# A DLRM tower with a two-layer CIN: gathers spaced by fills, tiles 1 to 3 prepared at other steps, the last tile's layer 1 in two halves

## The chip, the cores and the metric

The kernel runs on the 8 cores of one Trainium2 chip. Each core computes 256 of the 2048 samples, with the same program. The time is the device time of the slowest core in microseconds (us). Before the change it is 234.64 us, the median of 3 runs (231.22 to 235.36).

## The reference, cut to what matters

For every sample, 39 table rows of 16 numbers are fetched by index; this is `e` with shape (samples, F = 39, D = 16). Two CIN layers follow, then a small perceptron:

```python
def _cin_layer(h, h0, W, b):
    z = einsum('bhd,bmd->bhmd', h, h0)          # all products of a row of h and a row of h0
    z = z.reshape(z.shape[0], -1, z.shape[-1])
    return relu(einsum('oc,bcd->bod', W, z) + b[None, :, None])

y0 = _cin_layer(e, e, W0, b0)                   # 128 outputs
y1 = _cin_layer(y0[:, :64], e, W1, b1)          # 64 * 39 products, 128 outputs
z = sum over d of concat(y0[:, 64:], y1)        # 192 features
h = concat(z, dense_ctx)                        # 208
h = relu(h @ W_top1 + b_top1); h = relu(h @ W_top2 + b_top2); y = h @ W_top3
```

Nearly all the arithmetic is in the two `einsum`s with W0 and W1, in f32.

## The kernel before, in words

**Tiles.** A core's 256 samples are cut into 9 tiles: tiles 0 and 1 of 16 samples (256 columns, since a column is one sample at one d), tiles 2 to 8 of 32 samples (512 columns). Layer 0 of a tile has 4 steps (`S0`), layer 1 has 10 (`S1`). A step is one VectorE instruction that writes a product buffer `z` of up to two chunks of 128 rows (`pair_products`, line 785), and the TensorE products of those chunks with their weights (`products`, line 479). A f32 matmul of a chunk stands in the trace as two MATMUL records. There are 8 `z` buffers, so VectorE can be at most 8 steps ahead of TensorE. TensorE issues the products of a step two steps late (`LAG`).

**Order.** The order is written by hand. Stage t runs the layer 1 steps of tile t, and between them the 4 layer 0 steps of tile t + 1: after 6 layer 1 steps (`ORDER`), after 8 for t = 3 (`LATE_ORDER`); the last stage has layer 1 alone (`LAST_ORDER`). All five engines walk through this one order with semaphores between them.

**Preparing a tile.** POOL gathers the rows of a tile with indirect DMAs (line 426), 5 each for tiles 0 and 1, 10 for each later tile, 80 in all. For tiles 0 to 3 the rows are then split into three bf16 parts: VectorE takes the remainders (`rests`, lines 805 and 809), ScalarE rounds (`round_part`, line 616), VectorE transposes them into `ep` (`transpose_parts`, lines 826 or 819, and for tiles 0 and 1 a fold of two halves, lines 829 and 832). TensorE replicates `ep` over the partitions with selection matrices: `replicate_base` (lines 456, 457) makes the tile's base, which ScalarE copies to SBUF (`base_out`, line 632) and which goes to DRAM and back as rotated copies; `replicate` (line 466) makes one step's operand in PSUM. The table `PREPARE` says after which step of which stage the three pieces (rests, transpose, base) stand for each tile. From tile 4 on VectorE transposes the gathered rows directly (`turn`, line 794), and everything goes by way of DRAM (`copy_turned`).

**Outputs.** After the last layer 0 step of a tile ScalarE writes y0 (`layer0_out`, lines 658 to 667), for which the first layer 1 step of the tile waits; after the last layer 1 step it writes the relu of layer 1 (`layer1_out`, line 674). VectorE sums over d (`sum_over_d`, line 838; `last_sum`, line 849). TensorE then runs the perceptron's last part: products that need no layer 1 (`first_of`, line 501, and line 496), two filler matmuls (`keep_up`, line 529), and, once the last features are there, line 543 and what follows.

**Pace of the gathers.** Line 420 and line 422 hold each gather from the eleventh on until a certain step's products, or its `z`, are made. The weights of layer 1 beyond the first six chunks are loaded once the gathers of tile 1 have landed (line 373).

Of the kernel before, what the change touches and what calls it, by code (L numbers as in the profile page):

```python
# [5 lines left out]
B, F, D = B_ALL // CORES, 39, 16  # L6
# [54 lines left out]
def cols(t):  # L61
    return D * WIDTHS[t]


# [26 lines left out]


def chunks(layer, i):
    return [c for c in (2 * i, 2 * i + 1) if c < (C1 if layer else C0)]


def slots_of(layer, i):
    j = STEPS1[i][0] if layer else i
    return [s for s in (2 * j, 2 * j + 1) if s < (SLOTS if layer else C0)]
# [10 lines left out]
def steps_of(t):  # L110
    return LAST_ORDER if t == NT - 1 else LATE_ORDER if t == 3 else ORDER


def schedule():
# [3 lines left out]
    return order  # L118


def paces():

    steps = schedule()
    return [n for n in range(S0, len(steps)) if WIDTHS[steps[n][0]] == BT or n % 3 < 2]

# [32 lines left out]
def dlrm_cin_program(nc, dense_t, ids, first_row, tables, w0_a, w0_b, b0, w1_all, b1, wt1, bt1, wt2, bt2, wt3, bt2_row,  # L158
# [10 lines left out]
    with ctx:  # L169
# [35 lines left out]
        wide_rows = sb("wide_rows", [128, 2, 32 * D], f32)  # L205
        turned = sb("turned", [128, COLS], f32)
        rest1 = sb("rest1", [128, D, PER_GROUP], f32)
        rest2 = sb("rest2", [128, D, PER_GROUP], f32)
# [55 lines left out]
        mlp_in = sem("mlp_in")  # L264
        zeroed = sem("zeroed")
        blanked = sem("blanked")
        gathered = [sem(f"gathered{t}") for t in range(NT)]
# [143 lines left out]
        @block.gpsimd  # L411
        def _(pool):
            pace = paces()
            pool.wait_ge(idx_made, 1)
            for t in range(NT):
                for j in range(GATHERS[t]):
                    at = GATHER_AT[t] + j
                    k = at - AT_ONCE
                    if 0 <= k < S0:
                        pool.wait_ge(w_done, k + 1)  # L420
                    elif k >= S0:
                        pool.wait_ge(z_made, pace[k - S0] + 1)
                    if j == 0 and t >= DIRECT + 2:

                        pool.wait_ge(ep_made, t - 1)
                    pool.indirect_dma_start(row_of(t, j), None, tables,  # L426
                                            bass.IndirectOffsetOnAxis(ap=idx[:, at:at + 1], axis=0))\
                        .then_inc(gathered[t], 16)

        @block.tensor  # L430
        def _(pe):
# [37 lines left out]
            def products(n):  # L469
                t, layer, i = order[n]  # L470
                fresh = layer == 0 or t >= len(accs[1])
                first_step, final = i == 0, i == (S1 if layer else S0) - 1
                if first_step and t and fresh:

                    pe.wait_ge(y1_out if layer else y0_out, t - 1 if layer else 3 * t)
# [59 lines left out]
            def last_run():  # L535
# [64 lines left out]
        def _(act):  # L600
# [69 lines left out]
            def layer1_out(t):  # L670
                act.wait_ge(w_done, number[(t, 1, S1 - 1)] + 1)
                if t >= 2:
                    act.wait_ge(feat_made, t - 1)
                nc.scalar.activation(relus[:, t % 2, 0, 0:cols(t)], acc(1, t)[:, 0:cols(t)], ACT.Relu, bias=bias1[:, :])\  # L674
                    .then_inc(y1_out, 1)

# [79 lines left out]
        def _(dve):  # L756
            waited = set()

            def pair_products(n):
                t, layer, i = order[n]  # L760
                w, c = len(chunks(layer, i)), cols(t)
                if i == 0:
                    if layer:
                        dve.wait_ge(y0_out, 3 * t + 2)
                    elif t < DIRECT:
                        dve.wait_ge(base_made, t + 1)
                if layer and STEPS1[i] == (0, 1):

                    dve.wait_ge(y0_swapped, 4 * (t + 1))
# [11 lines left out]
                if n >= NZ:  # L781

                    dve.wait_ge(w_done, n - NZ + 1)
                factor = y2[:, t % 2, STEPS1[i][1], 0:c] if layer else bent_of(t)
                nc.vector.tensor_tensor(z[:, n % NZ, 0:w, 0:c], operand,  # L785
# [25 lines left out]
            def transpose_parts(t):  # L811
# [11 lines left out]
                if halves > 1:  # L823

                    dve.wait_ge(base_done, 1)
                nc.vector.transpose(wide[:, :], all_parts).then_inc(wide_made, 1)
                of_group = wide[:, :].rearrange("p (d g b) -> p d g b", d=D, g=2)
                dve.wait_ge(wide_made, halves)
# [12 lines left out]

            def last_sum(layer):
                if layer:
                    dve.wait_ge(y1_out, NT)
                    src, to = relus[:, (NT - 1) % 2, 0, 0:cols(NT - 1)], feats[:, 0, STARTS[NT - 1]:B]
                else:
                    dve.wait_ge(y0_out, 3 * NT)
                    src, to = relus[H1:128, (NT - 1) % 2, 1, 0:cols(NT - 1)], feats[H1:128, 1, STARTS[NT - 1]:B]
                nc.vector.tensor_reduce(to, src.rearrange("p (d b) -> p b d", d=D), mybir.AxisListType.X, ALU.add)\  # L849
                    .then_inc(feat1_last if layer else feat0_last, 1)  # L850

# [11 lines left out]
            dve.wait_ge(consts_in, 16 * CONSTS)  # L863
            transpose_parts(0)
            for n in range(S0):
                pair_products(n)
                if n == 0:
                    nc.vector.tensor_tensor(w0s[:, 2:C0, :], w0s[:, 2:C0, :], w0q[:, 2:C0, :], ALU.add)\
                        .then_inc(w0_sum, 1)
            n = S0  # L870
            for t in range(NT):
# [4 lines left out]
                for p in range(len(steps_of(t))):  # L876
# [4 lines left out]
                    for k in prepared_in(t, p, 1):  # L881
                        transpose_parts(k)
                    if t == 1 and p in (10, 11):
                        nc.vector.memset(wide_rows[:, p % 2, PER_GROUP * D:32 * D], 0.0).then_inc(widened, 1)
                    if t and p == SUM_AT:
                        sum_over_d(t - 1)
                    if t == NT - 1 and p == 3:
                        last_sum(0)
            last_sum(1)
            dve.wait_ge(mlp_in, 16 * MLPS)  # L890
# [96 lines left out]
```

## Time and profile before

| | before |
|---|---|
| median of 3 runs | 234.64 us (231.22 to 235.36) |
| the profiled execution's own time | 234.42 us |
| its span (first to last instruction, slowest core, core 7) | 232.6 us |
| spans of cores 0 to 3 | 223.7 to 225.1 us |
| spans of cores 4 to 7 | 227.6 to 232.6 us |
| busy share of the span: TensorE, VectorE, ScalarE, POOL | 91%, 68%, 25%, 41% |

The profiled execution took 1.8 us more than its span. Times in the rows are counted from the start of a core's span. A row of a timeline that has a bracket tells how long the engine was idle before it, and what ended that.

### The profile page before, as it was taken

What the parts mean: (1) busy time and instruction counts of PE and PEld (TensorE: products, weight loads), DVE (VectorE), ACT (ScalarE), POOL (GpSimd) and SP (SyncE); (2) the same over time, 40 slices, a digit from 0 to 9 for tenths busy, and PEclk for the clock granted to TensorE, in tenths of its full rate; (3) what the DMA queues carried; (4) which work ended last, traced back from release to release, by engine and by line L of the source; (5) the groups of instructions that cost most, each with busy time, mean ns of one, the idle gap of its engine ahead of it and who ended that gap; (6) DMA issues with size and microseconds to landing.
All of it is one profiled execution on the core that took longest, in us unless ns stands there. A gap on an engine that the chain in (4) does not pass through costs nothing.

```text
span 232.6 us, 1928 instructions; the slowest of 8 cores (223.7 to 232.6 us)
## 1 busy us (share of the span) xinstructions
PE 211.0 (91%) x613; PEld 106.2 (46%) x613; DVE 158.0 (68%) x171; ACT 57.6 (25%) x101; POOL 96.0 (41%) x84
## 2 busy tenths in 40 slices
PE   0268799869799999999999999999999999999996
PEld 0125578635444444444444444444444663444454
DVE  4038449457766989693998999299929964199412
ACT  2021606212810080006302600260026210360011
POOL 3753557737475588875888884000000000000000
PEclk9997999999999999999999999999999999999999
DMA  6615054019929939948977996896796000000000
GB/s 139 165 24 159 6 120 109 6 27 205 209 32 193 216 52 214 222 94 164 221 152 127 222 211 177 155 216 152 141 221 134 3 0 0 0 0 0 3 0 0
DMA packets 12486, 26.12 MB, mean 112 GB/s; under 512 B 5151, under 2 KB 7512, under 8 KB 11836
## 3 DMA queue, kind: packets, MB, share of 16 engines
q1 hardware_dynamic: 8278, 23.80, 46.1%
q0 software_dynamic: 2560, 0.66, 4.1%
q10 hardware_dynamic: 1638, 1.53, 2.4%
q8 instruction: 5, 0.08, 0.2%
q14 instruction: 5, 0.04, 0.1%
HBM read 24.82 MB, written 1.16 MB: 112 GB/s over the span
## 4 chain that ended last, share of the span: by engine, by line
PE 81%; DVE 5%; another core or an unknown queue 4%; ACT 3%; issue 3%; POOL 2%; DMA 1%; DVEq 0%; ACTq 0%
PE ps L479 74%; PE ps L466 2%; DVE z L785 2%; POOL rows L426 2%; DMA rows<-tables,idx 1%; ACT y L658 1%; PE ps L517 1%; ACT y L662 1%; PE ps L501 1%; PE ps L550 1%; ACT parts L616 1%; PE ps L510 0%; ACT rots L632 0%; PE ps L543 0%
## 5 line engine op out<-in xcount | busy, mean ns | idle before, releaser
L479 PE MATMUL ps<-z,w1s 128*128 128x512 f32 (+1 forms) x360 | 140.8, 545 | 1.7 <-DVE z L785 1.7
L785 DVE TENSOR_TENSOR z<-rots,y 128x1024 f32<-128x1024 f32 (+1 forms) x80 | 88.1, 1150 | 28.0 <-ACT y L658 21.9
L479 PEld LDWEIGHTS ps<-z,w1s 128*128 128x128 f32 x360 | 67.9, 190 | 69.1 <-issue 63.4
L426 POOL DMA_INDIRECT wide_rows<-tables,idx x50 | 66.3, 1327 | 22.7 <-issue 14.7
L479 PE MATMUL ps<-z,w0s 128*128 128x512 f32 (+1 forms) x126 | 52.6, 560 | 0.0
L426 POOL DMA_INDIRECT rows<-tables,idx x30 | 29.5, 983 | 23.5 <-DVE z L785 7.1
L658 ACT ACTIVATE y<-ps,bias 64x512 f32<-64x512 f32 (+1 forms) x18 | 11.4, 635 | 110.5 <-PE ps L479 71.1
L479 PEld LDWEIGHTS ps<-z,w0s 128*128 128x128 f32 x126 | 24.3, 198 | 23.1 <-issue 21.1
L785 DVE TENSOR_TENSOR z<-ps,rots 128x512 f32<-128x512 f32 (+2 forms) x16 | 13.3, 855 | 16.1 <-ACT rots L632 4.6
L662 ACT ACTIVATE y<-ps,bias 32x512 f32<-32x512 f32 (+1 forms) x36 | 22.8, 633 | 0.9
L785 DVE TENSOR_TENSOR z<-rots 128x1024 f32<-128x1024 f32 (+1 forms) x20 | 20.7, 1086 | 2.3 <-DMA rots<-copies 2.1
L466 PE MATMUL ps<-ep,sels 128*128 128x256 bf16 (+1 forms) x38 | 9.3, 322 | 6.5 <-DVE z L785 3.3
L533 PE MATMUL ps<-top1b 128*128 128x512 bf16 x13 | 4.7, 525 | 9.9 <-DMA selb<-sel_bent 9.9
L838 DVE TENSOR_REDUCE feats<-relus 128x64 f32<-128x1024 f32 (+1 forms) x8 | 13.5, 1689 | 0.0
L674 ACT ACTIVATE relus<-ps,bias 128x512 f32<-128x512 f32 (+1 forms) x9 | 5.8, 642 | 16.0 <-PE ps L479 14.7
L466 PEld LDWEIGHTS ps<-ep,sels 128*128 128x128 bf16 x38 | 3.3, 101 | 13.0 <-DVE z L785 5.4
L785 DVE TENSOR_TENSOR z<-ps,y 128x512 f32<-128x512 f32 x10 | 6.3, 686 | 3.5 <-ACT y L658 2.4
L849 DVE TENSOR_REDUCE feats<-relus 64x32 f32<-64x512 f32 (+1 forms) x2 | 2.1, 1034 | 8.3 <-ACT relus L674 8.3
L533 PEld LDWEIGHTS ps<-top1b 128*128 128x128 bf16 x13 | 1.6, 128 | 12.2 <-issue 12.0
L805 DVE TENSOR_TENSOR rest<-rows 128x80 f32<-128x80 f32 (+1 forms) x4 | 1.5, 367 | 8.1 <-DMA rows<-tables,idx 8.1
L667 ACT ACTIVATE relus<-ps,bias 64x512 f32<-64x512 f32 (+1 forms) x9 | 5.7, 637 | 0.2
L794 DVE STREAM_TRANSPOSE turned<-wide_rows 128x512 f32<-128x512 f32 x5 | 5.2, 1039 | 0.0
(55 smaller groups left out, 48.8 us busy)
## 6 DMA issues: line engine op xcount, KB each, us to landing
rots<-copies SPq DMA_DIRECT2D x64, 192.0 KB
rots<-copies SPq DMA_DIRECT2D x20, 256.0 KB
rots<-copies SPq DMA_DIRECT2D x12, 96.0 KB
rots<-copies SPq DMA_DIRECT2D x15, 64.0 KB
w1s<-w_all SPq DMA_DIRECT2D x1, 896.0 KB, 4.7
wide_rows<-tables,idx POOLq DMA_INDIRECT x50
copies<-turned ACTq DMA_DIRECT2D x15, 40.0 KB
top<-wt SPq DMA_DIRECT2D x1, 512.0 KB
```

The source lines that it names most:

```text
L426: pool.indirect_dma_start(row_of(t, j), None, tables, bass.IndirectOffsetOnAxis(ap=idx[:, at:at + 1], axis=0))\
L466: last = nc.tensor.matmul(to[:, c, 0:cols(t)], sels[:, s, :], ep_of(t), start=True, stop=True)
L479: last = nc.tensor.matmul(acc(layer, t)[:, 0:cols(t)], weights, z[:, n % NZ, c, 0:cols(t)], start=first_step and c == 0, stop=final and c ...
L501: nc.tensor.matmul(to, top1b[:, ms], feats[:, 1, lo:hi], start=True, stop=False)
L533: nc.tensor.matmul(acc(0, 0), blanks[:, 0:128], blanks[:, 0:512], start=True, stop=True)
L658: nc.scalar.activation(y2[half, t % 2, 0, 0:w], acc(0, t)[0:H1, 0:w], ACT.Relu, bias=bias0[0:H1, :])\
L662: nc.scalar.activation(y2[to, t % 2, 1, 0:w], acc(0, t)[by, 0:w], ACT.Relu, bias=bias0[by, :])\
L667: nc.scalar.activation(relus[H1:128, t % 2, 1, 0:w], acc(0, t)[H1:128, 0:w], ACT.Relu, bias=bias0[H1:128, :]).then_inc(y0_out, 1)
L674: nc.scalar.activation(relus[:, t % 2, 0, 0:cols(t)], acc(1, t)[:, 0:cols(t)], ACT.Relu, bias=bias1[:, :])\
L785: nc.vector.tensor_tensor(z[:, n % NZ, 0:w, 0:c], operand, factor.unsqueeze(1).to_broadcast([128, w, c]), ALU.mult).then_inc(z_made, 1)
L794: nc.vector.transpose(turned[:, :], wide_rows[:, t % 2, :].rearrange("p (j d) -> p d j", d=D))\
L838: nc.vector.tensor_reduce(feats[:, :, STARTS[t]:STARTS[t + 1]], relus[:, t % 2, :, 0:cols(t)].rearrange("p l (d b) -> p l b d", d=D), mybi ...
```

## The change

Six edits:

1. **Gathers.** The waits on the steps go. From the sixth gather on, each has a POOL memset of a scratch tile `strip` of 128 x 256 f32 ahead of it, and waits for it.
2. **Tiles 1 to 3 at other places.** Tile 1: its fold stands after step 1 of stage 0 and no longer before step 0, its base after step 3 and no longer after step 1. Tiles 2 and 3: rests one step later, transpose of tile 2 two steps later and of tile 3 one, base one later.
3. **Order of stage 1.** Layer 0 of tile 2 stands after 7 layer 1 steps of tile 1, not after 6 (`SECOND_ORDER`).
4. **ScalarE.** The relu of layer 1 of tile 0 stands before `prepare(2)`, no longer behind it.
5. **Layer 1 of tile 8 in two halves of 16 samples**, ten steps each: 20 steps of 256 columns. Each half has an accumulator of its own.
6. **Its end.** Relu and sum over d are made for each half; the first half's relu no longer waits for the second's products.

```diff
-LAST_ORDER = [(1, i) for i in range(S1)]
+SECOND_ORDER = [(1, i) for i in range(7)] + [(0, i) for i in range(S0)] + [(1, i) for i in range(7, S1)]
+LAST_ORDER = [(1, i) for i in range(2 * S1)]
...
-PREPARE = {1: ((0, -1), (0, -1), (0, 1)), 2: ((1, 1), (1, 2), (1, 4)), 3: ((2, 0), (2, 1), (2, 2)),
+PREPARE = {1: ((0, -1), (0, -1), (0, 3)), 2: ((1, 2), (1, 4), (1, 5)), 3: ((2, 1), (2, 2), (2, 3)),
            4: ((2, 10), None, None), 5: ((3, 9), None, None), 6: ((4, 6), None, None)}
...
-AT_ONCE = GATHER_AT[2]
+FOLD_AT = (0, 1)
+AT_ONCE, STRIP = GATHERS[0], 256
...
+def halved(t, layer):
+    return layer == 1 and t == NT - 1
+def step_cols(t, layer):
+    return cols(t) // 2 if halved(t, layer) else cols(t)
...
-                    k = at - AT_ONCE
-                    if 0 <= k < S0:
-                        pool.wait_ge(w_done, k + 1)
-                    elif k >= S0:
-                        pool.wait_ge(z_made, pace[k - S0] + 1)
+                    if at >= AT_ONCE:
+                        nc.gpsimd.memset(strip[:, :], 0.0).then_inc(strip_cleared, 1)
+                        pool.wait_ge(strip_cleared, at - AT_ONCE + 1)
...
+                half, i = divmod(i, S1)
...
-                    last = nc.tensor.matmul(acc(layer, t)[:, 0:cols(t)], weights, z[:, n % NZ, c, 0:cols(t)],
+                    last = nc.tensor.matmul(acc(layer, t + half)[:, 0:w], weights, z[:, n % NZ, c, 0:w],
...
-                pe.wait_ge(feat1_last, 1)
+                pe.wait_ge(feat1_last, 2)
...
+                w = step_cols(t, 1)
+                for half in range(2 if halved(t, 1) else 1):
+                    act.wait_ge(w_done, number[(t, 1, S1 - 1 + S1 * half)] + 1)
+                    nc.scalar.activation(relus[:, t % 2, 0, half * w:(half + 1) * w], acc(1, t + half)[:, 0:w],
+                                         ACT.Relu, bias=bias1[:, :]).then_inc(y1_out, 1)
...
+            layer1_out(0)
             prepare(2)
-            layer1_out(0)
...
+                if halved(t, layer):
+                    mine = slice(i // S1 * HALF, (i // S1 + 1) * HALF)
+                    nc.vector.tensor_tensor(
+                        z[:, n % NZ, 0:w, 0:c // 2].rearrange("p k (d b) -> p k d b", d=D),
+                        operand.rearrange("p k (d b) -> p k d b", d=D)[:, :, :, mine],
+                        factor.rearrange("p (d b) -> p d b", d=D)[:, :, mine].unsqueeze(1)
+                        .to_broadcast([128, w, D, HALF]), ALU.mult).then_inc(z_made, 1)
+                    return
...
+                    if (t, p) == FOLD_AT:
+                        fold_halves(1)
...
-            last_sum(1)
+            for half in range(2):
+                last_sum1(half)
```

What POOL issues, from its start. `rows` and `wide_rows` are the gathers' targets. Before:

```order
L976 MEMSET const-uint8-127 128x1
L411 UNCONDITIONAL_BRANCH
L426 DMA rows<-tables,idx 128x16 x30
L426 DMA wide_rows<-tables,idx 128x16 x50
L169 UNCONDITIONAL_BRANCH
```

And now, of the 75 pairs the first three:

```order
L425 UNCONDITIONAL_BRANCH
L438 DMA rows<-tables,idx 128x16 x5
L433 MEMSET strip 128x256
L438 DMA rows<-tables,idx 128x16
L433 MEMSET strip 128x256
L438 DMA rows<-tables,idx 128x16
L433 MEMSET strip 128x256
```

Only the first five gathers, those of tile 0, still stand back to back; no gather waits for another engine up to tile 5, and from tile 6 on only the first of a tile does (for `ep_made`), as before.

TensorE at the start of stage 2, with the base of tile 3 (`selb` and `sels` on `ep`, 512 columns). Before:

```order
L479 MATMUL ps<-z,w1s 128x512 [waits z_made,y1_out]
L479 MATMUL ps<-z,w1s 128x512
L456 MATMUL ps<-ep,selb 128x512 [waits ep_made,z_made]
L457 MATMUL ps<-ep,sels 128x512
L479 MATMUL ps<-z,w1s 128x512 [waits z_made]
L479 MATMUL ps<-z,w1s 128x512
```

And now:

```order
L493 MATMUL ps<-z,w1s 128x512 [waits z_made,y1_out]
L493 MATMUL ps<-z,w1s 128x512
L493 MATMUL ps<-z,w1s 128x512 [waits z_made]
L493 MATMUL ps<-z,w1s 128x512
L468 MATMUL ps<-ep,selb 128x512 [waits ep_made,z_made]
L469 MATMUL ps<-ep,sels 128x512
```

The products of one more step (two chunks) stand ahead of the base of tile 3.

VectorE at the same place (stage 2, steps 0 to 2; `rest` is tile 3's). Before:

```order
L785 TENSOR_TENSOR z<-rots,y 128x1024 [waits w_done,rots_in1_0,y0_out]
L805 TENSOR_TENSOR rest<-rows 128x160 [waits part1_made,gathered3]
L809 TENSOR_TENSOR rest<-rest 128x160 [waits parts_made,rest1_made]
L785 TENSOR_TENSOR z<-rots,y 128x1024 [waits w_done]
L819 STREAM_TRANSPOSE ep<-parts 128x512 [waits rep_done,base_done,parts_made]
```

And now:

```order
L810 TENSOR_TENSOR z<-rots,y 128x1024 [waits w_done,rots_in1_0,y0_out]
L810 TENSOR_TENSOR z<-rots,y 128x1024 [waits w_done]
L830 TENSOR_TENSOR rest<-rows 128x160 [waits part1_made,gathered3]
L834 TENSOR_TENSOR rest<-rest 128x160 [waits parts_made,rest1_made]
L810 TENSOR_TENSOR z<-rots,y 128x1024 [waits w_done,y0_swapped]
L844 STREAM_TRANSPOSE ep<-parts 128x512 [waits rep_done,base_done,parts_made]
```

The rests stand behind one more step, and the transpose with them.

## Rows read from the trace of the kernel before

**Rows 1.** Spans and granted TensorE clock of all cores; two of the eight.

```profile
core 0: 225.1 us, clock 1.000
...
core 7: 232.6 us, clock 0.993
```

**Rows 2.** Chain of waits, core 7: start us, length us, what.

```profile
14.21 3.42 another core or an unknown queue
...
41.51 5.94 another core or an unknown queue
...
75.87 105.58 PE ps L479 x246
...
198.45 26.80 PE ps L479 x62
225.25 0.86 PE ps L501 x8
226.12 0.60 PE ps L496 x2
226.71 0.54 PE ps L529 x2
```

**Rows 3.** Timeline of TensorE, core 7: start us, us, engine, line, names, count, [idle before].

```profile
37.03 6.21 PE L479 MATMUL ps<-z,w1s 128*128 128x256 f32 x28
...
56.51 5.33 PE L479 MATMUL ps<-z,w1s 128*128 128x256 f32 x20
63.47 0.38 PE L456 MATMUL ps<-ep,selb 128*128 128x512 bf16 x1 [1.63 <-DVE ep L819]
```

**Rows 4.** Timeline of VectorE, core 7.

```profile
1.46 0.48 DVE L853 MEMSET parts<- 128x512 uint32 x1
...
2.04 0.27 DVE L855 MEMSET feats<- 128x256 f32 x1
...
20.59 0.29 DVE L805 TENSOR_TENSOR rest<-rows 128x80 f32<-128x80 f32 x1
...
39.64 0.44 DVE L805 TENSOR_TENSOR rest<-rows 128x160 f32<-128x160 f32 x1
...
59.33 0.43 DVE L805 TENSOR_TENSOR rest<-rows 128x160 f32<-128x160 f32 x1
...
62.61 0.71 DVE L819 STREAM_TRANSPOSE ep<-parts 128x512 bf16<-128x512 bf16 x1 [1.36 <-ACT parts L616]
```

**Rows 5.** Timeline of ScalarE, core 7.

```profile
24.52 0.96 ACT L658 ACTIVATE y<-ps,bias 64x256 f32<-64x256 f32 x2 [2.98 <-PE ps L479]
...
62.03 0.55 ACT L616 ACTIVATE parts<-rest 128x160 bf16<-128x160 bf16 x2
```

**Rows 6.** Timeline of POOL, core 7: the last constant, gathers 5 and 80.

```profile
0.33 0.12 POOL L976 MEMSET const-uint8-127<- 128x1 uint8 x1
...
8.76 0.95 POOL L426 DMA_INDIRECT rows<-tables,idx  x1 [0.27 <-issue]
...
141.45 0.94 POOL L426 DMA_INDIRECT wide_rows<-tables,idx  x1 [0.27 <-issue]
```

**Rows 7.** Page, part 5: the gathers of rows into the wide buffers.

```profile
L426 POOL DMA_INDIRECT wide_rows<-tables,idx x50 | 66.3, 1327 | 22.7 <-issue 14.7
```

**Rows 8.** The gathers into the wide buffers on core 0: issue to landing.

```profile
DMA to landing us min/median/max: 2.9/6.0/9.5
```

**Rows 9.** Timeline of VectorE, core 7, the transpose of tile 8 and the step behind it.

```profile
157.38 1.04 DVE L794 STREAM_TRANSPOSE turned<-wide_rows 128x512 f32<-128x512 f32 x1
158.34 1.19 DVE L785 TENSOR_TENSOR z<-rots,y 128x1024 f32<-128x1024 f32 x1
```

**Rows 10.** Busy us and TensorE clock in a stretch after an idle one, core 7.

```profile
20.00:24.00 4.00, 4.00 (x14) 2.97 (x14) 2.61 (x7) 0.62 (x2) 1.89 (x2) 0.57 0.36 122
```

**Rows 11.** Timeline of VectorE, core 7, the end.

```profile
226.01 1.02 DVE L849 TENSOR_REDUCE feats<-relus 128x32 f32<-128x512 f32 x1 [8.30 <-ACT relus L674]
```

**Rows 12.** VectorE groups by shape, core 7, 0 to 80 us: 256 columns, two slots.

```profile
L785 DVE TENSOR_TENSOR z<-rots,y 128x512 f32<-128x512 f32 x10 | 6.4, 668 | 0.0
```

More of the change, by code:

```diff
@@ L90, with step1 @@
 assert all(bent(p + k) == (bent(p) + k) % F for p, n in BENT_PIECES for k in range(n))
+def step1(i):
+    return STEPS1[i % S1]
 def chunks(layer, i):
+    i = i % S1 if layer else i
     return [c for c in (2 * i, 2 * i + 1) if c < (C1 if layer else C0)]
 def slots_of(layer, i):
-    j = STEPS1[i][0] if layer else i
+    j = step1(i)[0] if layer else i
     return [s for s in (2 * j, 2 * j + 1) if s < (SLOTS if layer else C0)]
@@ L110, in steps_of @@
 def steps_of(t):
-    return LAST_ORDER if t == NT - 1 else LATE_ORDER if t == 3 else ORDER
+    return LAST_ORDER if t == NT - 1 else LATE_ORDER if t == 3 else SECOND_ORDER if t == 1 else ORDER
 def schedule():
@@ L118, in schedule @@
     return order
-def paces():
-    steps = schedule()
-    return [n for n in range(S0, len(steps)) if WIDTHS[steps[n][0]] == BT or n % 3 < 2]
 def in_psum(t, layer, i):
@@ L206, in dlrm_cin_program @@
         turned = sb("turned", [128, COLS], f32)
+        strip = sb("strip", [128, STRIP], f32)
         rest1 = sb("rest1", [128, D, PER_GROUP], f32)
@@ L265, in dlrm_cin_program @@
         zeroed = sem("zeroed")
+        strip_cleared = sem("strip_cleared")
         blanked = sem("blanked")
@@ L412, in _ @@
         def _(pool):
-            pace = paces()
             pool.wait_ge(idx_made, 1)
@@ L471, in products @@
                 fresh = layer == 0 or t >= len(accs[1])
+                half, i = divmod(i, S1)
                 first_step, final = i == 0, i == (S1 if layer else S0) - 1
+                w = step_cols(t, layer)
                 if first_step and t and fresh:
-                    pe.wait_ge(y1_out if layer else y0_out, t - 1 if layer else 3 * t)
+                    pe.wait_ge(y1_out if layer else y0_out, t + half - 1 if layer else 3 * t)
                 pe.wait_ge(z_made, n + 1)
@@ L766, in pair_products @@
                         dve.wait_ge(base_made, t + 1)
-                if layer and STEPS1[i] == (0, 1):
+                if layer and i < S1 and STEPS1[i] == (0, 1):
                     dve.wait_ge(y0_swapped, 4 * (t + 1))
@@ L783, in pair_products @@
                     dve.wait_ge(w_done, n - NZ + 1)
-                factor = y2[:, t % 2, STEPS1[i][1], 0:c] if layer else bent_of(t)
+                factor = y2[:, t % 2, step1(i)[1], 0:c] if layer else bent_of(t)
+                if halved(t, layer):
[6 more added lines that the diff above has]
+                    return
                 nc.vector.tensor_tensor(z[:, n % NZ, 0:w, 0:c], operand,
@@ L826, in transpose_parts, with fold_halves @@
                 nc.vector.transpose(wide[:, :], all_parts).then_inc(wide_made, 1)
+            def fold_halves(t):
+                halves = sum(w == HALF for w in WIDTHS[:t + 1])
                 of_group = wide[:, :].rearrange("p (d g b) -> p d g b", d=D, g=2)
@@ L840, in sum_over_d, with last_sum0, last_sum1 @@
                                         mybir.AxisListType.X, ALU.add).then_inc(feat_made, 1)
[L842 to L850, printed above, removed]
+            def last_sum0():
+                dve.wait_ge(y0_out, 3 * NT)
+                nc.vector.tensor_reduce(feats[H1:128, 1, STARTS[NT - 1]:B],
+                                        relus[H1:128, (NT - 1) % 2, 1, 0:cols(NT - 1)].rearrange("p (d b) -> p b d", d=D),
+                                        mybir.AxisListType.X, ALU.add).then_inc(feat0_last, 1)
+            def last_sum1(half):
+                w, at = step_cols(NT - 1, 1), STARTS[NT - 1] + HALF * half
+                dve.wait_ge(y1_out, NT + half)
+                src = relus[:, (NT - 1) % 2, 0, half * w:(half + 1) * w]
+                nc.vector.tensor_reduce(feats[:, 0, at:at + HALF], src.rearrange("p (d b) -> p b d", d=D),
+                                        mybir.AxisListType.X, ALU.add).then_inc(feat1_last, 1)
             nc.vector.memset(top1b[:, :], 0.0).then_inc(blanked, 1)
@@ L864, in _ @@
             transpose_parts(0)
+            fold_halves(0)
             for n in range(S0):
@@ L887, in _ @@
                     if t == NT - 1 and p == 3:
-                        last_sum(0)
-            last_sum(1)
+                        last_sum0()
+            for half in range(2):
+                last_sum1(half)
             dve.wait_ge(mlp_in, 16 * MLPS)
```

3 lines of the change are left out of this document (removed).

## The prediction, made before the changed kernel ran

> **What bounds the kernel now.** I first read the spans of all cores [rows 1]: core 0 takes 225.1 us, core 7 takes 232.6 us, and the slowest core is the time. So I work on core 7. Then the chain of waits [rows 2], followed backwards: from 75.87 us on it is TensorE without a break, 246 matmuls in 105.58 us (0.429 us each at 512 columns), later 62 in 26.80 us, and at the very end the perceptron's pieces. Nothing there waits for another engine, so what can be won lies before 75.87 us or after 225.25 us. Two pieces of the chain before it have no releaser that the trace shows (3.42 us at 14.21, 5.94 us at 41.51); core 0, with the same program, has neither. Third, TensorE's timeline [rows 3]: a hole of 1.63 us before the base of tile 3, ended by VectorE's transpose. Last, the timelines of VectorE, ScalarE and POOL around the places that the change touches.
>
> **The change, part by part.**
>
> *Base of tile 3.* The products before the hole end at 56.51 + 5.33 = 61.84 us, and the base starts at 63.47 us [rows 3]. The transpose waited 1.36 us for ScalarE [rows 4], whose last rounding ended at 62.03 + 0.55 = 62.58 us [rows 5]; the roundings stand behind tile 2's layer 0 outputs, so their time does not depend on when VectorE makes the rests (59.33 us [rows 4]; about 60.6 us when one step of 1.2 us goes first, still before 61.7 us). The transpose thus still ends near 63.3 us. TensorE now has one more step before the base, 4 x 0.429 = 1.72 us [rows 2], and runs until 63.56 us. The hole goes: **-1.63 us**. What would be late next is the base's copy by ScalarE, and layer 0 of tile 3 starts four steps later, so nothing.
>
> *Base of tile 1.* Before, its two bf16 matmuls lay in an idle time of TensorE (it waited for the layer 0 outputs, 24.52 us [rows 5]). Now they stand behind the first layer 1 products. The nearest row is the tile 3 base, 0.38 us for one matmul of 512 columns [rows 3]; these have 256: I take **+0.2 us** (0 to 0.4). The fold moves in VectorE's order to a place where it waited for the swapped outputs anyway: 0.
>
> *Tile 2, stage 1's order, ScalarE's swap.* TensorE has 28 matmuls without a break there, in 6.21 us [rows 3], and the distance from the base to its first user stays one step. I take 0, with 0.5 us either way, since core 7's unexplained 5.94 us lies here.
>
> *Halves of tile 8.* Layer 1's 40 matmuls of 0.429 us = 17.2 us become 80 of 256 columns. The 28 of that width in 6.21 us [rows 3] give 0.222 us each, half of 0.429 us gives 0.215 us: 17.2 to 17.7 us. The 6.21 us hold the end of the last one, so I lean to the lower bound: **+0.1 us** (0 to 0.5). VectorE makes 20 steps at 0.668 us [rows 12] = 13.4 us, and its sums over d cover three times 512 columns in that stretch, at 1.02 us each [rows 11]: 16.5 us against TensorE's 17.2 us, with a head start. It keeps ahead. If the strided halves ran at half that rate, 1.3 us, VectorE would need 29 us and, with some 5 us of head start, the end would come some 7 us later; I hold that for unlikely, because this step reads as many elements as the one of rows 12, in runs of 16.
>
> *The end.* After the last product TensorE runs 0.86 + 0.60 + 0.54 = 2.00 us of other matmuls, until 227.25 us, before it needs the features [rows 2]. They were ready at 226.01 + 1.02 = 227.03 us [rows 11]. The halved relu and sum make them ready earlier, but TensorE's own 2.00 us stays: 0 (at most -0.1).
>
> *The gathers.* 75 memsets of 128 x 256 f32 on POOL, with a wait for each. The trace has none of that size on POOL. From below: POOL's small constants take 0.12 us [rows 6]. VectorE's memset of the same shape takes 0.27 us, one of twice the columns 0.48 us [rows 4]. From above: 0.48 us plus one more issue gap of 0.27 us [rows 6] = 0.75 us. I take m = 0.45 us (0.27 plus part of a gap), nearest to the row of the same shape. By the Trainium skill, page "GPSIMD Engine Reference", section on elementwise cost, a simple loop takes 1.03 to 1.8 cycles per element at 1.2 GHz; as an estimate that is 0.22 to 0.38 us for 256 elements, before dispatch, and the sum would stay the same.
>
> With a spacing of 0.95 + 0.27 = 1.22 us before [rows 6], tile 0 ends at 9.71 us as before. Tile 1: 9.71 + 5 x (1.22 + 0.45) = 18.1 us, plus 2.0 us until its rows have landed (the least from issue, 2.9 us [rows 8], less the 0.95 us of the issue) = 20.1 us; core 7's VectorE took them at 20.59 us [rows 4]. The layer 1 weights, loaded behind these rows, come as much later; their first user is the fourth layer 1 step, well behind the outputs of 24.52 us [rows 5]. Hidden here; core 0 may lose a little, which it can afford by 7.5 us. Tile 2: 9.71 + 15 x 1.67 + 2.0 = 36.8 us, needed at 39.64 us. Tile 3: 53.5 us, needed after 59.33 us [rows 4]. The later gathers took 1.33 us each [rows 7], so 1.60 us with the gap, plus m. Tile 8 ends at 9.71 + 25 x 1.67 + 50 x 2.05 = 154.0 us instead of 142.4 us [rows 6]; it lands about 6.0 us after issue (up to 9.5) [rows 8], so near 158.7 us. Its transpose stood at 157.38 us [rows 9]. TensorE needs the step behind it after 208 more matmuls from 75.87 us: 165.1 us; less 1.19 us for the step and 1.04 us for the transpose [rows 9] it may start as late as 162.9 us, or 161.6 us once 1.3 us are won. Hidden, with 3 us to spare: 0.
>
> The later gathers are long where VectorE multiplies two SBUF operands, 1.33 us in the mean against 0.95 us [rows 6, 7]. By the Trainium skill, page "SBUF — State Buffer", section "Who interferes with whom", such a VectorE instruction blocks a POOL one that reads SBUF, and not one that only writes; by that the memsets are not stretched, which no row here can show.
>
> **The sum:** -1.63 + 0.2 + 0.1 = -1.3 us. The profiled execution took 234.42 us, which is 0.2 us below the median of 234.64 us; so **233.1 us**.
>
> **The rivals.**
>
> *A, slower: the gathers' rate becomes the bound.* Tile 8 lands at 9.71 + 25 x (1.22 + m) + 50 x (1.60 + m) + 4.7 = 124.9 + 75 m. It decides from the point where that passes 161.6 us: m = 0.49 us. Beyond it VectorE stands at a transpose, `z` runs out and TensorE waits; each 0.1 us of m costs 7.5 us. At m = 0.60 us: 233.1 + 8.3 = 241.4 us. It is worse than 2% from m = 0.57 us. Before that it is 233 to 239 us. For it: the margin is only 0.04 us per gather, and a wait can undo the overlap of issuing. Against: the row of the same shape takes 0.27 us, and a hole needs the long landing too. A TensorE hole costs twice: after core 7's idle at 15 to 18 us its clock was 0.57 in the mean over the next 4 us, thus partly at 1.2 GHz [rows 10].
>
> *B, faster: the unexplained waits go.* 3.42 and 5.94 us of core 7's chain have no visible releaser [rows 2] and core 0 has none of them. If other places and another rhythm of POOL's DMAs let the second die's cores run like core 0: 225.1 + 1.8 (the time's excess over the span) - 1.3 = 225.6 us; half of it, 229.4 us. For: they stand at the very places that are moved. Against: nothing ties them to the gathers, and the runs of before vary by 4 us.
>
> *C, nothing is won.* ScalarE's roundings wait for rests that now come later, or the hole moves one step on: 234.4 to 235.5 us.
>
> **How the numbers follow.** Forecast 0.50 (231.5 to 234.4 us), A 0.27, B 0.13, C 0.10. 2% of 234.64 us, about what a measurement of this kernel can tell from no change, is 4.7 us. Faster than 229.9 us: B alone, 0.12. Slower than 239.3 us: the part of A with m over 0.57 us, 0.18. Within: 0.70. The range goes from 229.5 us (half of B) to 239.0 us (A up to m = 0.57 us, and strided halves in part); outside are about 0.1 on each side.
>
> **What would show it.** Right: no idle time before the base of tile 3, an unbroken TensorE chain from there, POOL spacing near 1.7 us early and 2.0 us late, the last gather near 154 us, the chain's end still through the filler matmuls. Wrong: a POOL spacing over 2.1 us, VectorE idle for gathered rows at the transposes of tiles 5 to 8, TensorE holes after 76 us, half-steps on VectorE over 0.9 us, or a slowest core whose unexplained waits have gone or grown.

## The result and the profile after

The changed kernel takes **232.16 us**, the median of 20 runs (230.69 us the fastest), against 233.78 us for the kernel before in 20 runs beside it. The ratio is 0.9933 with a 95% interval from 0.9911 to 0.9955: 0.7% faster. The prediction was 233.1 us; its size and sign came out, but by other causes than its steps. The profiled execution took 231.63 us. Ratios leave out executions over 1.5% above the fastest of their kernel; among them are single ones of 255 to 270 us (one of the 20 here, 270.03 us), in which some cores of one die had a granted clock of 0.82 to 0.95.

The spans of the cores show that another thing happened than was forecast. The view lists span and granted TensorE clock:

```profile
core 1: 229.8 us, clock 0.993
...
core 4: 226.7 us, clock 1.000
...
core 7: 229.5 us, clock 0.993
die 0 (median of its cores): 229.1 us, clock 0.993
die 1 (median of its cores): 227.9 us, clock 0.993
```

Before:

```profile
die 0 (median of its cores): 224.2 us, clock 1.000
die 1 (median of its cores): 229.5 us, clock 0.996
```

Core 7 took 232.6 us then [rows 1]. Now the slowest core is 2.8 us quicker and the first die 4.9 us slower. Core 7's chain of waits is now given only from 60.54 us on, so it can't tell what became of the two "unknown" pieces. The timelines can: a wait whose end no event of the core's own trace explains is marked `<-remote` there (called an unseen wait below), and none of 1 us or more is left on TensorE, VectorE or ScalarE of any core. Core 7 had two on VectorE and ScalarE before, of 3.52 and 5.51 us. The chain's long unbroken piece is as long as before, but starts 3.14 us earlier [rows 2]:

```profile
60.68 0.58 PE ps L468
61.26 0.43 PE ps L469
61.69 4.38 PE ps L493 x8
...
72.73 105.58 PE ps L493 x246
...
195.30 26.91 PE ps L493 x102
222.21 0.86 PE ps L515 x8
223.07 0.60 PE ps L510 x2
223.67 0.54 PE ps L543 x2
```

TensorE's timeline on core 7 answers to [rows 3]. The hole ahead of tile 3's base did not go. It more than doubled, and the eight products behind it ran in part at the lower clock:

```profile
22.73 1.97 PE L493 MATMUL ps<-z,w1s 128*128 128x256 f32 x8 [1.93 <-DVE z L810]
...
60.68 0.58 PE L468 MATMUL ps<-ep,selb 128*128 128x512 bf16 x1 [3.57 <-DVE ep L844]
...
61.49 4.58 PE L493 MATMUL ps<-z,w1s 128*128 128x512 f32 x8
```

VectorE's timeline says why: it was at the rests of tile 3 at 54.42 us and waited 3.54 us for gathered rows, where before it waited for nothing [rows 4]. POOL had issued the last of those gathers long before:

```profile
57.96 0.45 DVE L830 TENSOR_TENSOR rest<-rows 128x160 f32<-128x160 f32 x1 [3.54 <-DMA rows<-tables,idx]
```

```profile
49.49 0.95 POOL L438 DMA_INDIRECT rows<-tables,idx  x1 [0.27 <-POOL strip L433]
50.45 0.33 POOL L433 MEMSET strip<- 128x256 f32 x1
```

Issued by 50.44 us, the rows were there 7.5 us later. The busy shares of core 7's DMA engines (last but one figure, after the clock) show what lay between. From 46 to 54 us they are full, with the rotated copies of tile 2, 12 transfers of 192 KB issued from 44.09 us on:

```profile
42.00:46.00 4.00, 4.00 (x17) 2.30 (x16) 3.91 (x4) 0.00 (x0) 3.35 (x6) 1.00 0.45 108
46.00:50.00 4.00, 4.00 (x11) 1.84 (x10) 3.55 (x7) 0.00 (x0) 3.29 (x5) 1.00 0.97 215
50.00:54.00 4.00, 3.76 (x16) 2.64 (x15) 1.93 (x2) 3.25 (x5) 3.46 (x5) 1.00 1.04 222
54.00:58.00 4.00, 3.11 (x8) 1.08 (x6) 0.47 (x2) 1.54 (x4) 3.19 (x7) 1.00 0.53 103
```

On core 0 of the kernel before, the same load also filled the engines from 46 to 54 us (shares 1.00 and 1.01), but the last gather of tile 3 had been issued at 44.52 us, ahead of it. That the load is what delays the rows is read from these times; no run here takes the load away.

### The profile page after: what moved, and what is told of

Read it like the earlier page. It is cut to its first block, busy times and chain, and to the rows that moved or that the text cites. A ratio compares the mean times of both kernels' runs of the same rounds, so it can differ in the third digit from the quotient of the medians.

```text
span 229.8 us, 2096 instructions; the slowest of 8 cores (226.7 to 229.8 us)
## 1 busy us (share of the span) xinstructions
PE 210.7 (92%) x653; PEld 113.7 (49%) x653; DVE 159.2 (69%) x182; ACT 57.8 (25%) x102; POOL 120.4 (52%) x159
## 4 chain that ended last, share of the span: by engine, by line
PE 65%; POOL 23%; issue 5%; DMA 4%; DVE 2%; ACT 0%; DVEq 0%
PE ps L493 60%; POOL rows L438 13%; POOL strip L433 5%; POOL wide_rows L438 5%; DMA wide_rows<-tables,idx 4%; PE ps L531 1%; PE ps L515 1%; PE ps L564 1%; DVE z L810 1%; PE ps L524 0%; DVE relus L887 0%; PE ps L557 0%; PE ps L537 0%; PE ps L510 0%; PE ps L543 0%
## 5 line engine op out<-in xcount | busy, mean ns | idle before, releaser
L493 PE MATMUL ps<-z,w1s 128*128 128x512 f32 (+1 forms) x400 | 142.3, 510 | 3.2 <-DVE z L810 3.2
L493 PEld LDWEIGHTS ps<-z,w1s 128*128 128x128 f32 x400 | 75.8, 191 | 65.1 <-issue 56.9
L810 DVE TENSOR_TENSOR z<-rots,y 128x1024 f32<-128x1024 f32 (+1 forms) x70 | 76.4, 1139 | 17.8 <-ACT y L672 12.4
L438 POOL DMA_INDIRECT wide_rows<-tables,idx x50 | 65.0, 1300 | 13.5 <-POOL strip L433 13.5
L493 PE MATMUL ps<-z,w0s 128*128 128x512 f32 (+1 forms) x126 | 51.0, 546 | 0.0
L438 POOL DMA_INDIRECT rows<-tables,idx x30 | 30.9, 1029 | 11.2 <-POOL strip L433 6.8
L493 PEld LDWEIGHTS ps<-z,w0s 128*128 128x128 f32 x126 | 23.3, 190 | 22.9 <-issue 20.4
L433 POOL MEMSET strip<- 128x256 f32 x75 | 24.4, 325 | 0.1
L804 DVE TENSOR_TENSOR z<-rots,y 128x512 f32<-128x512 f32 x20 | 12.4, 689 | 8.6 <-ACT y L672 7.0
L547 PE MATMUL ps<-top1b 128*128 128x512 bf16 x13 | 5.2, 569 | 10.3 <-DMA selb<-sel_bent 10.3
```

The lines of the kernel that those rows point to most:

```text
L433: nc.gpsimd.memset(strip[:, :], 0.0).then_inc(strip_cleared, 1)
L438: pool.indirect_dma_start(row_of(t, j), None, tables, bass.IndirectOffsetOnAxis(ap=idx[:, at:at + 1], axis=0))\
L493: last = nc.tensor.matmul(acc(layer, t + half)[:, 0:w], weights, z[:, n % NZ, c, 0:w], start=first_step and c == 0, stop=final and c == le ...
L547: nc.tensor.matmul(acc(0, 0), blanks[:, 0:128], blanks[:, 0:512], start=True, stop=True)
L804: nc.vector.tensor_tensor(z[:, n % NZ, 0:w, 0:c // 2].rearrange("p k (d b) -> p k d b", d=D), operand.rearrange("p k (d b) -> p k d b", d= ...
L810: nc.vector.tensor_tensor(z[:, n % NZ, 0:w, 0:c], operand, factor.unsqueeze(1).to_broadcast([128, w, c]), ALU.mult).then_inc(z_made, 1)
```

## The experiments

**The kernel before once more.** No edit.

> The kernel before, unchanged, profiled a second time. Theory 1 (the waits without a visible releaser on cores 4 to 7 belong to this program): they stand again before the same instructions of VectorE and ScalarE, 3 to 4 us each, cores 0 to 3 near 224 us, the slowest of cores 4 to 7 at 229 to 233 us. Theory 2 (they come and go from one execution to the next): other cores or other places, or none, and a slowest span that differs from 232.6 us by more than 1 us.

Measured: 234.1 us, ratio 1.005 [1.000, 1.010]. This time the first die was the long one:

```profile
die 0 (median of its cores): 230.9 us, clock 0.996
die 1 (median of its cores): 224.1 us, clock 1.000
```

The unseen waits thus belong to the program and not to core 7: one die has them, the other takes 224 us. Which die it is goes with the chip. The kernel before ran 62 times beside the experiments, on four chips. Its first die is the longer one in all 21 runs on one chip and all 11 on another, its second die in all 13 on a third and in 16 of 17 on the fourth; the one left over is an execution of 270.80 us.

What such a wait is, core 7 of the first profile shows. TensorE had the base of tile 2 ready at 43.67 us, and ScalarE's copy of it began 3.8 us later:

```profile
43.29 0.38 PE L457 MATMUL ps<-ep,sels 128*128 128x512 bf16 x1
```

```profile
47.47 1.02 ACT L632 ACTIVATE rots<-ps 128x1024 f32<-128x1024 f32 x1 [5.51 <-remote]
```

**The new pace alone.** The kernel before, with only POOL's part changed (and `AT_ONCE` and `strip`, as in the change):

```
-                    k = at - AT_ONCE
-                    if 0 <= k < S0:
-                        pool.wait_ge(w_done, k + 1)
-                    elif k >= S0:
-                        pool.wait_ge(z_made, pace[k - S0] + 1)
+                    if at >= AT_ONCE:
+                        nc.gpsimd.memset(strip[:, :], 0.0).then_inc(strip_cleared, 1)
+                        pool.wait_ge(strip_cleared, at - AT_ONCE + 1)
```

> The kernel before with the new pace of the gathers alone (75 memsets; all places, orders and the whole last tile as before). Theory 1 (the pace does both: it takes the unexplained waits away and makes tile 3's rows late): no wait of 3 us without a releaser on cores 4 to 7; VectorE waits some 4 to 5 us for the rows of tile 3, TensorE's hole before the base of tile 3 is about 5 us, all spans 228 to 231 us, ratio 0.99 to 1.00. Rival (the places take the unexplained waits away): they stay, on top of the later rows, slowest core 235 us or more, ratio 1.01 to 1.02.

Measured: 233.47, 234.00, 261.41 and 262.51 us. In the two quicker ones all eight cores took 229.5 to 232.2 us, and in the profiled one (233.47 us) no unseen wait of 1 us or more is left on any core. Tile 3's rests, here one step earlier, waited 4.34 us for their rows on core 7, and TensorE's hole was 4.56 us:

```profile
56.24 0.44 DVE L805 TENSOR_TENSOR rest<-rows 128x160 f32<-128x160 f32 x1 [4.34 <-DMA rows<-tables,idx]
```

```profile
58.95 0.38 PE L456 MATMUL ps<-ep,selb 128*128 128x512 bf16 x1 [4.56 <-DVE ep L819]
```

So both effects, the waits that go and the rows that come late, are the pace's.

**All but the pace.** The changed kernel with the pace of the kernel before.

> The changed kernel with the gathers paced by the steps as before (edits 2 to 6 alone). The forecast's step on tile 3: no hole before the base of tile 3 on any core, its part of -1.63 us shows in full; cores 0 to 3 at 222 to 223 us. Theory 1: the unexplained waits stand on cores 4 to 7, slowest core 230 to 231 us, ratio about 0.993. Rival (the places take them away): all cores at 222 to 225 us, ratio 0.96.

Measured: 232.87, 234.11, 238.37 and 261.63 us. In the profiled one the unseen waits were back, on the first die (its median 228.9 us, core 1 at 231.1 us); the second die's median was 224.3 us. There, free of both effects, the other edits can be read one by one. TensorE on core 5:

```profile
22.03 1.97 PE L496 MATMUL ps<-z,w1s 128*128 128x256 f32 x8 [1.93 <-DVE z L813]
52.40 3.67 PE L496 MATMUL ps<-z,w1s 128*128 128x512 f32 x8 [0.24 <-DVE z L813]
56.37 0.38 PE L471 MATMUL ps<-ep,selb 128*128 128x512 bf16 x1 [0.30 <-DVE ep L847]
```

Core 4 of the kernel before, run again, had holes of 0.45 and 1.09 us around tile 1's base, and before tile 3's:

```profile
55.01 0.38 PE L456 MATMUL ps<-ep,selb 128*128 128x512 bf16 x1 [1.62 <-DVE ep L819]
```

That makes -1.32 us at tile 3, +0.39 us at tile 1 and +0.24 us for a new small one at the start of stage 2. With 0.1 us for the halves the sum is -0.6 us. The spans agree: the undisturbed die's cores have a median of 223.75 us in the three executions under 240 us, against 224.4 us in the 21 of the kernel before on the same chip.

**Dense early gathers.** The changed kernel without memsets for tiles 1 to 3 (`if t >= DIRECT:` in place of `if at >= AT_ONCE:`), so that gathers follow each other 1.22 us apart.

> The changed kernel with the memsets only from tile 4 on; the gathers of tiles 1 to 3 stand back to back, so tile 3's last is issued near 40 us instead of 50 us, before the rotated copies of tile 2 are loaded. Theory 1 (rows of tile 3 land late since they are issued into that load): no wait for these rows, no hole before the base of tile 3 and no half clock behind it, spans 3.5 to 5 us shorter than the changed kernel's on every core, time 226 to 228 us, ratio 0.97. Rival (the gathers land late whatever their issue, or the unexplained waits need the memsets to stay away): spans as the changed kernel's or waits of 3 us without a releaser on cores 4 to 7, ratio 0.99 or more.

Measured: 280.4 us (279.4 to 284.9 in six runs). In the profiled one, one die took 270.8 to 277.6 us, the other 223.2 to 225.1 us. The timeline of VectorE on core 3 of the long die:

```profile
19.43 0.69 DVE L810 TENSOR_TENSOR z<-ps,rots 128x512 f32<-128x512 f32 x1 [2.15 <-remote]
30.35 0.69 DVE L810 TENSOR_TENSOR z<-ps,rots 128x512 f32<-128x512 f32 x1 [10.22 <-issue]
44.80 0.42 DVE L810 TENSOR_TENSOR z<-ps,rots 128x256 f32<-128x256 f32 x1 [13.76 <-remote]
```

The longest stands on core 1, where ScalarE took up at 68.97 us the layer 0 sums of tile 0 that TensorE had finished at 35.16 us, 33.8 us before:

```profile
34.10 1.06 PE L493 MATMUL ps<-z,w0s 128*128 128x256 f32 x2
```

```profile
68.97 0.96 ACT L672 ACTIVATE y<-ps,bias 64x256 f32<-64x256 f32 x2 [34.46 <-remote]
```

These are the kernel before's waits, grown, and POOL, which waits for no other engine here until tile 6, had issued all of its early gathers by 42 us. **The waits come from how densely the gathers are issued.** The spacing is what the change buys; the late rows are its price.

**Shorter memsets.** `STRIP = 64` and, later, `STRIP = 128` in place of 256.

> The changed kernel with the memset ahead of each gather at 128 x 64 instead of 128 x 256: a shorter memset, so a spacing of about 1.35 us instead of 1.55 us (dense is 1.21 us). Theory 1 (the waits without a releaser come with dense gathers, and any gap with a wait in it keeps them away): all cores stay within 227 to 230 us or better, tile 3's rows are issued 5 us earlier and the hole before its base shrinks to under 2 us: 229 to 231 us. Theory 2 (what counts is the rate of the gathers, in steps): one die shows waits without a releaser of several us between 14 and 75 us again, and the time is 235 us or more, between the changed kernel's 232 and the dense one's 280 us.

> The changed kernel with the memset at 128 x 128: a spacing of 1.43 to 1.45 us, between the 1.38 us that gave 277 us and the 1.55 us that gives 232 us. Theory (the rate decides, with a sharp edge): either 232 us or less without waits that have no releaser, or 260 us and more with them; nothing between. Rival (the cost grows gradually with the rate): 235 to 250 us.

Measured: 277.0 us (6 runs) and 276.0 us (4 runs), each with one long die. POOL's 30 early gathers (durations min, median, max in ns; first and last start), in this order: dense (core 3), 64 columns (core 5), 128 columns (core 7), the changed kernel (core 7):

```profile
L438 POOL DMA_INDIRECT rows<-tables,idx x30: 940/944/1080, 3.8 to 39.1; - x30
```

```profile
L438 POOL DMA_INDIRECT rows<-tables,idx x30: 940/949/1542, 3.8 to 44.4; - x30
```

```profile
L438 POOL DMA_INDIRECT rows<-tables,idx x30: 940/949/1156, 3.8 to 45.0; - x30
```

```profile
L438 POOL DMA_INDIRECT rows<-tables,idx x30: 940/949/1204, 4.3 to 49.5; - x30
```

Over 29 distances that is 1.22, 1.40, 1.42 and 1.56 us. The first three cost over 40 us, the last nothing of the kind. A gap between two gathers is not enough, and the edge is sharp. The long die is again a matter of the chip: in all 22 executions of these three kernels and of the one with ten dense gathers (below) it is the die that is long in the kernel before on the same chip.

The 64-column run also shows who waits for what. Core 5, TensorE, ScalarE and VectorE:

```profile
34.37 0.27 PE L469 MATMUL ps<-ep,sels 128*128 128x256 bf16 x1
...
34.70 1.89 PE L493 MATMUL ps<-z,w1s 128*128 128x256 f32 x8
36.43 0.38 PE L478 MATMUL ps<-ep,sels 128*128 128x256 bf16 x2
43.66 0.60 ACT L646 ACTIVATE rots<-ps 128x512 f32<-128x512 f32 x1 [11.21 <-remote]
...
48.05 1.29 DVE L810 TENSOR_TENSOR z<-ps,y 128x512 f32<-128x512 f32 x2 [14.76 <-remote]
```

ScalarE's copy at 43.66 us needs the base that TensorE finished at 34.64 us. TensorE itself had gone on, to 36.8 us. The same holds for the other long waits named here: the waiting engine reads from PSUM what TensorE had finished 3 to 34 us before (13.0 us at 44.80 us of the dense run, 33.8 us on its core 1), while VectorE follows ScalarE, and the other way round, without such a delay.

**Bursts at the same mean rate.** Five memsets ahead of every fifth gather instead of one ahead of each:

```
-                    if at >= AT_ONCE:
-                        nc.gpsimd.memset(strip[:, :], 0.0).then_inc(strip_cleared, 1)
-                        pool.wait_ge(strip_cleared, at - AT_ONCE + 1)
+                    if at >= AT_ONCE and at % 5 == 0:
+                        for k in range(5):
+                            nc.gpsimd.memset(strip[:, :], 0.0).then_inc(strip_cleared, 1)
+                            pool.wait_ge(strip_cleared, at - AT_ONCE + k + 1)
```

> The changed kernel with the same number of memsets, but five in a row ahead of every fifth gather: bursts of five gathers 1.21 us apart and then 3.2 us of memsets, the same mean rate as in the changed kernel (1.55 us and more each). Theory 1 (the mean rate over many gathers decides): no waits without a releaser, 231 to 234 us. Theory 2 (the distance from one gather to the next decides, so evenness is what helps): waits without a releaser on one die as in the kernel before or worse, 235 us or more.

Measured: 234.2 and 239.5 us, but no unseen wait on any core; seven cores took 230.3 to 231.3 us. The eighth took 237.6 us for another reason, one gather of 10.5 us (below). So a burst of five does no harm when a pause follows: the rate over many gathers decides (1.55 to 1.61 us each here), not the distance of two. This rests on two executions, one of them profiled.

**Tile 1 dense again.** Both tiles' preparation later (next experiment), and `AT_ONCE = GATHER_AT[2]`, so that ten gathers in a row are dense before the 1.55 us spacing begins.

> As the kernel with both places later, but tile 1's five gathers are issued without a memset again, so ten gathers in a row are dense (1.21 us apart) as in the kernel before; from tile 2 on they are 1.55 us apart. Theory 1 (the waits without a releaser come from a long stretch of dense gathers; ten are few enough): tile 1's rows land 3 us earlier, the hole of 1.9 us ahead of tile 1's first steps goes, no waits without a releaser: 1 to 2 us faster than the kernel with both places later. Theory 2 (already ten dense gathers call them up, as before's 3.42 us at 14.21 us suggest): one die shows waits without a releaser of 1 to 6 us at 14 to 20 us again, and nothing is won.

Measured: 251.6 us (244.8 to 259.1). Unseen waits of 2 to 5 us from 19 us to 47 us on one die, thus long after the dense ten. Mean distance over the early gathers: 1.45 to 1.49 us. The kernel before also begins with ten dense gathers and is denser where nothing holds it up (1.36 us on core 1), yet the long die of its two profiled executions loses only 2 to 9 us. One difference is that its gathers wait for steps of the other engines: when these are held up, the gathers pause too. A memset pauses for nobody. That this feedback is what keeps the old pace out of the 250 to 280 us region fits all runs here; none isolates it.

**Preparing tile 3 later.** If only late rows make the hole, two steps more of work ahead of it should fill it.

```
-... 3: ((2, 1), (2, 2), (2, 3)),
+... 3: ((2, 3), (2, 4), (2, 5)),
-    return LAST_ORDER if t == NT - 1 else LATE_ORDER if t == 3 else ...
+    return LAST_ORDER if t == NT - 1 else LATE_ORDER if t in (2, 3) else ...
```

> The changed kernel with tile 3 prepared two steps later: rests, transpose and base at the steps 3, 4 and 5 of tile 2's layer 1 instead of 1, 2 and 3, and eight instead of six layer 1 steps of tile 2 ahead of tile 3's layer 0. Everything else is as changed. Theory 1 (tile 3's rows land late, and that alone makes the hole before its base): TensorE has 2 x 1.72 = 3.4 us more work ahead of the base, so the hole of 3.57 us shrinks to under 0.5 us on every core, the half clock behind it goes too, and the time falls by 3 to 4 us, to 228 to 229.5 us. Rival (what is late is not the rows but a chain through ScalarE and VectorE that moves with the step order): the hole moves two steps on and keeps over 2 us; 231 to 233 us.

Measured: 232.4 us, ratio 0.9930 [0.9901, 0.9960], the same as the changed kernel. The hole before tile 3's base is gone on all cores; here core 7:

```profile
55.10 7.10 PE L493 MATMUL ps<-z,w1s 128*128 128x512 f32 x16 [0.24 <-DVE z L810]
62.04 0.38 PE L468 MATMUL ps<-ep,selb 128*128 128x512 bf16 x1
```

Core 7 ended 2.0 us earlier. But on cores 1, 3 and 4 VectorE now stood 5.6 to 5.7 us at the transpose of tile 4, whose rows come later with the even pace too, and TensorE ran dry there for 3.1 to 3.2 us, here core 1:

```profile
77.43 2.07 PE L493 MATMUL ps<-z,w0s 128*128 128x512 f32 x2 [3.22 <-DVE z L810]
```

Theory 1 had the hole right and the time wrong: it left out the next gathered tile in line.

**Tile 4's transpose later as well** (`4: ((2, 12), None, None)`).

> The kernel with tile 3 prepared two steps later, and now the transpose of tile 4's gathered rows two steps later too (at step 12 of tile 2 instead of step 10). In the run before, the hole at tile 3's base was gone, but on the slower cores TensorE ran dry for 3.1 us behind the wait of VectorE for tile 4's rows, which landed at 75.75 us on core 1. Theory 1 (all of the even gathers' price is late rows at two places): no hole over 0.5 us between 30 us and the end on any core, slowest core 227 us or less, time 228 to 229.5 us. Rival (a late wait only moves on to the next user, the copies and their loads): a hole of 2 us or more shows at tile 4's layer 0, and the time stays at 231 to 233 us.

Measured: 233.1 us in the median of 12 runs (230.78 to 236.02), ratio 0.9928 [0.9889, 0.9968]. In the profiled one six cores took 225.8 to 227.6 us and core 0 229.3 us. Core 7 took 230.9 us, with one unseen wait, with gathers 1.55 us apart:

```profile
24.64 0.96 ACT L672 ACTIVATE y<-ps,bias 64x256 f32<-64x256 f32 x2 [4.70 <-remote]
```

So late rows were what made most cores of the changed kernel slow. The time did not fall with them: in each of the 12 runs one or two cores stand at 229 to 234 us and set it. The unseen wait is the one such event seen in this kernel's trace; what the others were is not shown.

**A wider start.** As the last, with memsets of 384 columns ahead of ten gathers (`strip[:, 0:STRIP if at < 15 else 256]`).

> As the kernel with both places of tiles 3 and 4 two steps later, but the memsets ahead of the first ten spaced gathers (tile 1 and half of tile 2) have 384 columns, all others 256. By the two sizes measured (0.17 us for 64, 0.33 us for 256) a memset of 384 takes about 0.44 us, so those gathers are 1.66 us apart. In the kernel with both places later one core still had waits without a releaser of 4.70 us at 20 us, while six cores took 225.8 to 227.6 us, against 226.7 to 229.8 us in the changed kernel. Theory 1 (1.55 us apart is just at the edge, and the first stretch is where it tips): no wait of over 2 us that is marked as released by another core, on any core; undisturbed cores about 1.5 us later through tile 1's and tile 4's rows, all within 227 to 229 us, time 229 to 231 us. Rival (such waits come now and then at any spacing): one or two cores are at 230 us or more again, and the time is 232 to 234 us.

Measured: seven runs, 229.96, 230.62, 230.73, 234.28, 236.31, 237.54 and 261.86 us. The ratio of 0.9864 [0.9811, 0.9918] rests on three of them, those under 231 us, and the slower ones are partly the kernel's own doing. The profiled one (236.31 us) has no unseen wait, and six cores at 226.0 to 228.4 us. Cores 1 and 2 took 234.5 us. On core 1:

```profile
119.31 9.91 POOL L438 DMA_INDIRECT wide_rows<-tables,idx  x1 [0.27 <-POOL strip L433]
```

```profile
141.39 3.78 PE L493 MATMUL ps<-z,w1s 128*128 128x512 f32 x4 [5.58 <-DVE z L810]
```

One gather of 9.91 us made tile 7's rows late, and TensorE stood for 5.58 us. Two of the seven runs are quicker than the changed kernel's quickest of 20 (230.69 us), but the median is not. So a version that beats both is in sight and not shown.

**The last tile whole.** The halves undone: ten steps of 512 columns, one relu, one sum.

> The changed kernel with layer 1 of the last tile whole again: ten steps of 512 columns, one relu, one sum. Theory (my term for the halves, +0.1 us, was right): within 0.5 us of the changed kernel, near 232.1 us, and the stretch behind 195 us takes 26.80 instead of 26.91 us. Rival (the halves cost or bring something at the end that the chain does not show): over 1 us away from it in either direction.

Measured: 230.49, 231.96, 232.37 and 255.45 us, ratio 0.9888 [0.9819, 0.9958]. The chain's piece on core 7 is 0.10 us shorter than with halves (26.91 us):

```profile
196.32 26.81 PE ps L493 x62
```

## Why the prediction was right or wrong

- **Base of tile 3, -1.63 us: wrong.** Measured +1.94 us on core 7 (3.57 against 1.63 us [rows 3]), and 0.9 us more in the eight products behind it (4.58 against 3.67 us for eight at the full clock, as at 52.40 us of the third experiment). Two steps failed. I took the landing of the rows as 2.0 us after the end of the issue, from the least of rows 8, at a place where the copies fill the DMA engines; it was 7.5 us. The early gathers of core 0 of the kernel before took 2.3, 2.7 and 6.2 us from issue to landing (least, median, most), so even that trace had a warning. And I took the time at which they are needed, 59.33 us, from a core that was 6 to 8 us late; freed of its waits it needed them at 54.42 us. With the old pace the step itself works: the hole shrinks from 1.62 to 0.30 us.
- **Base of tile 1, +0.2 us: sign right, too small.** By the third experiment the holes there grew from 1.54 to 1.93 us, +0.39 us. For the order of stage 1 and ScalarE's swap I had taken 0, with 0.5 us either way; the new hole of 0.24 us at the start of stage 2 lies within that.
- **Halves, +0.1 us: right.** 26.91 against 26.80 us; VectorE's 20 half steps took 0.68 to 0.69 us each, so strided halves cost what whole rows do [rows 12].
- **The end, 0: right.** The last sum (222.75 us + 0.58 us) is over while TensorE is at its other matmuls, and the path still leads through them.
- **Memset, m = 0.45 us: 0.33 us.** It was nearer to VectorE's 0.27 us than I took, and none was stretched (at most 0.36 us on any core). So the spacing was 1.55 us early and not 1.67 us. The Trainium skill, page "GPSIMD Engine Reference", section "Elementwise — side-by-side cycle accounting", states 1.03 to 1.8 cycles per element, from which the estimate for 256 elements was 0.22 to 0.38 us; the trace agrees (75 memsets, mean 325 ns):

```profile
L433 POOL MEMSET strip<- 128x256 f32 x75 | 24.4, 325 | 0.1
```

- **The gathers, hidden: half right.** Tile 8's last gather was issued by 147.6 us on core 7 and by 152.6 us on the latest core, against the 154.0 us forecast, and cost nothing, so rival A did not decide. But "hidden" failed for tile 3 on all cores and on core 1 for tile 4 (1.07 us at 78.80 us).
- **Rival B** is the mechanism that won. The unseen waits went, which was also the prediction's own last sign of being wrong; I gave it 0.13 and said that nothing ties them to the gathers. The runs tie them. Its price was off the other way: it expected the freed cores at 225.1 us, while the late rows put all cores at 226.7 to 229.8 us.

The gain of 1.6 us is the difference of two larger terms, not my sum: about 8 us of unseen waits off the slowest core, and 4 to 5 us of lateness put on the average core, some 6 us on the slowest of the eight. My 233.1 us was near by cancellation, which is luck.

## What to carry to other kernels

When some cores of one program show waits without a releaser and others none, look at what POOL issues at that time and vary its rate, before believing that they are noise. Compare on one chip, since here the chip decides which die has them. When a transfer is moved, take its time to land from a row under the load that it will meet, and its deadline from the fastest core, since the change may free the slow ones. Even a good pace only shifts the bound to the next gathered tile: move all of their users, not the first.

## What the hardware showed

- With gathers by POOL 1.22 to 1.42 us apart over some 30 of them, VectorE and ScalarE of one die saw up to 34 us late what TensorE had finished (33.8 us on core 1 of the dense run); with ten at 1.21 us and the rest at 1.55 us (1.46 us in the mean) the waits were 2 to 5 us, and from 1.52 us on they were rare (4.70 us once, 2.45 us once, over 2 us). The die goes with the chip (all but one of 62 executions of the kernel before, on four chips); the other die runs undisturbed with the same gathers. The two rare waits, too, stand on the die that is the long one on their chip. How a gather holds up TensorE's results is open; no run here looks inside.
- Single gathers take 4.2 to 4.9 us in all these kernels, up to twice per core, mostly near 115 to 125 and 134 to 148 us; the usual one takes 0.95 us. Single ones of 6.5 or 9.9 to 10.5 us stand only in six of the kernels with memsets (the changed one among them) and in none with the old pace, whose longest took 4.91 us. At tile 8 even 9.91 us is hidden (core 4 of the changed kernel, at 142.71 us); at tile 7 it costs 5.3 to 6.0 us of TensorE's time (three cores in two kernels). The cause stayed open.
- TensorE's granted clock was 1.00 in 50 to 56 us and 0.84 in 56 to 62 us on core 7, the stretch with the 3.57 us hole: the base's matmuls behind it took 0.58 us, at the lower of the two levels, against 0.38 us [rows 3].
